# Column sums of a softmax moved from TensorE to additions by GpSimd and the DMA engines, heads written out, exponentials in three parts

### What is the reference?

```
x = x + _layernorm(_L0_attn_ref(_layernorm(x), w_qkv, w_o))      # x: 1 x 2048 x 256, 16 heads of 128
x = x + _layernorm(_L0_ffn_ref(_layernorm(x), w1, b1, w2, b2))   # ternary weights, 256 -> 1024 -> 256

# in _L0_attn_ref
scores = jnp.einsum('bhqd,bhkd->bhqk', q, k) / jnp.sqrt(jnp.float32(D_HEAD))
probs = jax.nn.softmax(scores, axis=-1)
values = jnp.einsum('bhqk,bhkd->bhkd', probs, v)
values = values.transpose(0, 2, 1, 3).reshape(b, s, N_HEADS * D_HEAD)
out = jnp.einsum('bsf,fh->bsh', values, w_o)
```

### Which lines change?

TensorE multiplies the exponentials of only two of the 16 units by `rinv` (in the last head eight). Seven units, the even ones, are scaled in place by ScalarE and added up by GpSimd in `pool_sum`; seven, the odd ones, are scaled by GpSimd and added up in `dma_sum` by DMAs with an addition. TensorE reads both sums once a head. The exponentials have seven SBUF buffers in place of two. `ps_c` is gone: the scores use six banks as a ring of three pairs, and one pair is lent once a head to the column sums and their turning. A unit has three exponentials: two of one bank and one of two banks, and so three row sums; VectorE adds and inverts them for two units at once. The high parts of queries and keys are now written by ScalarE and no longer by VectorE. GpSimd makes the feed-forward weights ternary in small parts of 256 columns, one a head, and keeps them in HBM until the feed-forward layers load them. The loop over heads is written out, so the order of the products between the scores can differ by unit.

The diff, cut to its core (of the removed lines, which the printed functions show, only a few are kept):

```diff
+    PAIR = 2 * BANK
+    PAIRS = 3
+    SUM_SLOT, TURN_SLOT = 3, 4
+    BUFS = 7
+    EXPS = 3
+    BY_ACT = [0, 2, 4, 6, 8, 10, 12]
+    BY_DMA = [1, 3, 5, 7, 9, 11, 13]
+    BY_PE = [14, 15]
+    BY_ACT_LAST = [0, 2, 4, 6]
+    BY_DMA_LAST = [1, 3, 5, 7]
+    BY_PE_LAST = list(range(8, UNITS))
+    SCALES = len(BY_ACT)
+    ADDS = SCALES - 1
...
+    def ring_pair(r, j):
+        return (2 * r + j + (1 if r > SUM_SLOT else 0)) % PAIRS
+    SUM_PAIR = (2 * SUM_SLOT + 2) % PAIRS
+    def buffer(h, u):
+        return (UNITS * h + u) % BUFS
...
-        ps_s = ctx.enter_context(nc.psum_tensor("ps_s", [P, BANKS + 1, BANK], F32))
-        ps_c = ctx.enter_context(nc.psum_tensor("ps_c", [P, BANK], F32))
+        ps_s = ctx.enter_context(nc.psum_tensor("ps_s", [P, 2 * PAIRS, BANK], F32))
...
+            def scale_unit(h, u):
+                i = BY_DMA.index(u)
+                pool.wait_ge(rinv_ready, sums_of_pair(h, u))
                 if i == 0:
...
+                    need(pool, dma_sum_read, h)
+                rows = probs[:, buffer(h, u), :]
+                pool.tensor_scalar(rows if i else dma_sum[:, :], rows, rinv[:, u % RING:u % RING + 1], 1.0,
+                                   ALU.mult, ALU.mult).then_inc(pool_scaled, 1)
+            def add_by_dma(h, u):
+                i = BY_DMA.index(u)
+                pool.wait_ge(pool_scaled, SCALES * h + i + 1)
+                if i > 1:
+                    pool.wait_ge(dma_added, 16 * (ADDS * h + i - 1))
+                pool.dma_start(dma_sum[:, :], probs[:, buffer(h, u), :], accum_op=ALU.add).then_inc(dma_added, 16)
+            def add_scaled(h, u):
+                i = BY_ACT.index(u)
+                pool.wait_ge(act_scaled, SCALES * h + i + 1)
+                need(pool, pool_added, ADDS * h + i - 1)
+                pool.tensor_tensor(pool_sum[:, :], probs[:, buffer(h, u), :], pool_sum[:, :], ALU.add).then_inc(pool_added, 1)
...
+            def head(h):
+                weights(h)
+                if h == 1:
+                    pool.wait_ge(thresholds, 3)
+                    quantise(1, 0, BANK, 0, 0)
+                    quantise(0, 0, QP, 1, 0)
+                elif 1 < h < LAST:
+                    m, i = h % 2, h // 2
+                    quantise(m, QP * (i + m), QP, h, i)
+                for u in by_dma(h):
+                    scale_unit(h, u)
+                    if u != BY_DMA[0]:
+                        add_by_dma(h, u)
+                        add_scaled(h, u - 1)
+            for h in range(HEADS):
+                head(h)
...
+            def scores(h, r, bank):
+                j = bank // 2
+                if r == SUM_SLOT + 2 and j == 0 and h > 0:
+                    pe.wait_ge(c_col_done, h)
+                else:
+                    n, of_pair = divmod(2 * UNITS * h + 2 * r + j - (2 if r == SUM_SLOT + 1 else 3), 2)
+                    if of_pair == 0:
+                        need(pe, exp_done, EXPS * n + bank % 2 + 1)
+                    elif bank % 2 == 0:
+                        need(pe, exp_done, EXPS * n + 3)
...
+            def sum_rows(bank, column, rows, start, stop):
                 for b in range(BANKS):
...
+                    ins = pe.matmul(bank[32 * b:32 * b + 1, :], column, rows[:, b * BANK:(b + 1) * BANK],
+                                    start=start, stop=stop)
+                return ins
+            def sum_pool_adds(h, bank, start, stop=False):
+                pe.wait_ge(pool_added, ADDS * h + len(by_act(h)) - 1)
+                return sum_rows(bank, ones[:, 0:1], pool_sum, start, stop).then_inc(pool_sum_read, 1)
+            def sum_dma_adds(h, bank, start, stop=False):
+                pe.wait_ge(dma_added, 16 * (ADDS * h + len(by_dma(h)) - 1))
+                return sum_rows(bank, ones[:, 0:1], dma_sum, start, stop).then_inc(dma_sum_read, 1)
+            def sum_unit(h, u, bank, start, stop=False):
+                pe.wait_ge(rinv_ready, sums_of_pair(h, u))
+                return sum_rows(bank, rinv[:, u % RING:u % RING + 1], probs[:, buffer(h, u), :], start, stop)
+            def column_sums(h):
+                pe.wait_ge(exp_done, EXPS * (UNITS * (h + 1) + SUM_SLOT))
+                sum_unit(h, 14, sum_bank, True).then_inc(c_added, 1)
+                sum_unit(h, 15, sum_bank, False).then_inc(c_added, 1)
+                sum_pool_adds(h, sum_bank, False)
+                sum_dma_adds(h, sum_bank, False, True)
...
+                if r == SUM_SLOT and bank == 3 and inner:
+                    column_sums(h - 1)
+                if r == TURN_SLOT and bank == 3 and inner:
                     turn_columns(h - 1)
...
+                if r == 4 and bank == 3:
+                    queries(h, 2)
...
+            def exp_pair(h, r, j):
+                if j == 0:
+                    act.wait_ge(max_ready, UNITS * h + r + 1)
+                    buffer_free(h, r)
+                for bank in range(2 - 2 * j):
+                    act.activation(probs[:, buffer(h, r), bank * BANK:(bank + 1) * BANK], score_bank(r, bank), ACT.Exp,
                                    bias=negmax[:, r % 2:r % 2 + 1], scale=1.0,
...
+                                   accum_out=rowsum[:, r % 4, bank:bank + 1]).then_inc(exp_done, 1)
+                if j == 1:
+                    act.activation(probs[:, buffer(h, r), PAIR:2 * PAIR], score_pair(r, 1), ACT.Exp,
+                                   bias=negmax[:, r % 2:r % 2 + 1], scale=1.0,
+                                   accum_out=rowsum[:, r % 4, 2:3]).then_inc(exp_done, 1)
+            def scale_unit(h, u):
+                act.wait_ge(rinv_ready, sums_of_pair(h, u))
+                if u == BY_ACT[0]:
+                    need(act, pool_sum_read, h)
+                rows = probs[:, buffer(h, u), :]
+                act.activation(rows if u else pool_sum[:, :], rows, ACT.Copy,
...
+            def row_sums(h, u):
+                pairs = sums_of_pair(h, u)
+                dve.wait_ge(exp_done, 2 * EXPS * pairs)
+                two = slice(u % 4, u % 4 + 2)
+                dve.tensor_reduce(total[:, two], rowsum[:, two, :], AX_X, ALU.add).then_inc(sum_step, 1)
+                dve.wait_ge(sum_step, pairs)
+                dve.reciprocal(rinv[:, u % RING:u % RING + 2], total[:, two]).then_inc(rinv_ready, 1)
...
-            def queries(h, c):
-                dve.wait_ge(q_ready, 4 * h + c + 1)
-                dve.tensor_scalar(q_hi[:, c % 2, :], ps_x[:, X_QUERIES, :], SCALE, None, ALU.mult).then_inc(q_hi_done, 1)
-                queries_lo(h, c)
```

More of the change, by code:

```diff
@@ L324, in _ @@
                 inverse_deviation(b, slice(b * BT, (b + 1) * BT))
-            split_query_key(0, 0)
+            split_keys(0)
+            split_queries(0)
             pool.wait_ge(xn_ready, XB)
             pool.memset(acc[:, :, :], 0.0).then_inc(acc_zeroed, 1)
[L329 to L364, removed]
@@ L406, in _ @@
[L406 to L419 removed]
+            split_keys(1)
@@ L616, in head, with others @@
-            def head(h, par, h0=False, last=False):
-                for r in range(UNITS):
-                    slot(h, par, r, h0, last)
-            head(0, 0, h0=True)
-            head(1, 1)
-            for it in range(1, HEADS // 2 - 1):
-                head(2 * it, 0)
-                head(2 * it + 1, 1)
-            head(LAST - 1, 0)
-            head(LAST, 1, last=True)
+            def others(h, r, bank):
+                inner, after = h > 0, h < LAST
+                if r == 0 and bank == 1:
+                    queries(h, 1)
+                if r == 1 and bank == 1 and after:
+                    keys(h + 1, 0)
+                if r == 2 and bank == 1 and inner:
+                    values(h - 1, 0)
+                if r == 3 and bank == 0 and after:
+                    keys(h + 1, 1)
+                if r == SUM_SLOT and bank == 3 and inner:
+                    column_sums(h - 1)
+                if r == TURN_SLOT and bank == 3 and inner:
+                    turn_columns(h - 1)
+                if r == 4 and bank == 3:
+                    queries(h, 2)
+                if r == 6 and bank == 1 and inner:
+                    output(h - 1, 0)
+                    output(h - 1, 1)
+                if r == 6 and bank == 3 and inner:
+                    values(h - 1, 1)
+                if r == 7 and bank == 3 and after:
+                    keys(h + 1, 2)
+                if r == 8 and bank == 1 and inner:
+                    output(h - 1, 2)
+                if r == 9 and bank == 0 and inner:
+                    output(h - 1, 3)
+                if r == 10 and bank == 0:
+                    queries(h, 3)
+                if r == 11 and bank == 1 and inner:
+                    values(h - 1, 2)
+                if r == 12 and bank == 0 and after:
+                    keys(h + 1, 3)
+                if r == 12 and bank == 3:
+                    if inner:
+                        output(h - 1, 4)
+                    else:
+                        bank_free("t", 0, 0)
```

(232 more changed lines are left out.)

534 lines of the change are left out of this document (247 added, 287 removed).

### What does the profiler show before the change?

The page is one execution under the profiler, slowest core; times in us unless marked ns, Lnnn a source line. Parts: engine busy times, 40 slices in busy tenths (PEclk is TensorE's granted clock), DMA queues, the critical chain, the costliest instruction groups (busy, mean ns, idle before and its releaser), DMA issues.

```text
span 1419.4 us, 20895 instructions
## 1 busy us (share of the span) xinstructions
PE 1376.0 (97%) x7282; PEld 1008.3 (71%) x7282; DVE 1179.5 (83%) x2661; ACT 984.0 (69%) x2336; POOL 689.0 (49%) x354
## 2 busy tenths in 40 slices
PE   5999999999999999999999999999999999997998
PEld 4667767777767777676777777777767677665988
DVE  7988889888888888888888888888888888777873
ACT  2787767686777777776768778686777777553443
POOL 4363526264453626263544535261635457981443
PEclk9999999999999999999999999999999999999999
DMA  3100000000000000000000000000000000010001
GB/s 100 54 15 8 9 1 16 0 9 8 8 9 8 9 8 9 1 9 7 8 9 8 9 8 9 1 15 1 8 9 8 1 23 8 23 45 16 23 17 36
DMA packets 16008, 20.33 MB, mean 14 GB/s; under 512 B 1440, under 2 KB 11808, under 8 KB 15904
## 3 DMA queue, kind: packets, MB, share of 16 engines
q1 hardware_dynamic: 15904, 19.01, 4.3%
HBM read 16.91 MB, written 2.10 MB: 13 GB/s over the span
## 4 chain that ended last, share of the span: by engine, by line
PE 90%; DVE 5%; issue 2%; ACT 1%; POOL 1%; DMA 0%; POOLq 0%; DVEq 0%; ACTq 0%
PE ps_s L468 53%; PE ps_x L468 25%; PE ps_c L525 10%; DVE qmax L926 2%; PE ps_c L533 1%; PE ps_s L558 1%; DVE stats L837 1%; ACT probs L738 1%; DVE tmp L849 0%; DVE probs L849 0%; POOL rstd L306 0%; POOL hid_lo L443 0%; DMA acc<-in_x 0%; ACT weighted L750 0%; PE ps_s L492 0%
## 5 line engine op out<-in xcount | busy, mean ns | idle before, releaser
L738 ACT ACTIVATE probs<-ps_s,negmax 128x512 f32<-128x512 f32 x1024 | 690.8, 687 | 328.1 <-DVE negmax L930 320.2
L926 DVE TENSOR_REDUCE qmax<-ps_s 128x1 f32<-128x512 f32 x1024 | 690.3, 687 | 159.4 <-PE ps_s L468 157.0
L392 POOL TENSOR_TENSOR weighted_sum<-weighted,weighted_sum 128x2048 f32<-128x2048 f32 x90 | 415.0, 4611 | 406.7 <-ACT weighted L750 295.6
L468 PE MATMUL ps_s<-k_hi,q_hi 128*128 128x512 f32 x1024 | 419.8, 410 | 0.3
L468 PE MATMUL ps_s<-k_hi,q_lo 128*128 128x512 f32 x1024 | 401.3, 392 | 0.0
L468 PE MATMUL ps_s<-k_lo,q_hi 128*128 128x512 f32 x1024 | 400.0, 391 | 0.0
L468 PEld LDWEIGHTS ps_s<-k_hi,q_hi 128*128 128x128 f32 x1024 | 191.6, 187 | 187.6 <-ACT probs L738 80.1
L468 PEld LDWEIGHTS ps_s<-k_hi,q_lo 128*128 128x128 f32 x1024 | 192.2, 188 | 44.2
L468 PEld LDWEIGHTS ps_s<-k_lo,q_hi 128*128 128x128 f32 x1024 | 192.6, 188 | 27.3
L738 ACT ACTIVATION_READ_ACCUMULATOR probs<-ps_s,negmax 128x1 f32 x1024 | 207.3, 202 | 0.0
L525 PE MATMUL ps_c<-probs,rinv 128*1 128x512 f32 x1208 | 157.3, 592 | 5.8 <-DVE rinv L938 5.8
(11 more groups left out here) (124 smaller groups left out, 1787.4 us busy)
## 6 DMA issues: line engine op xcount, KB each, us to landing
wqk_raw<-in_w_qk SPq DMA_DIRECT2D x16, 256.0 KB, 2.6
ffn_raw<-in_w SPq DMA_DIRECT2D x16, 256.0 KB, 3.0
acc<-in_x SPq DMA_DIRECT2D x4, 512.0 KB, 5.8
wv_raw<-in_w_v SPq DMA_DIRECT2D x16, 128.0 KB, 2.0
wo_raw<-in_w_o SPq DMA_DIRECT2D x16, 128.0 KB, 2.0
x_stage<-in_x SPq DMA_DIRECT2D x4, 512.0 KB, 4.7
out<-acc SPq DMA_DIRECT2D x8, 256.0 KB, 2.1
b<-in_b SPq DMA_DIRECT2D x1, 128.0 KB, 6.3
```

What stands on the lines that cost most here:

```text
L392: pool.tensor_tensor(weighted_sum[:, :], weighted[:, :], weighted_sum[:, :], ALU.add).then_inc(weighted_added, 1)
L468: ins = pe.matmul(ps, a, b, start=first and i == 0, stop=last and i == n - 1)
L738: act.activation(probs[:, r % 2, b * BANK:(b + 1) * BANK], ps_s[:, score_bank(r, b), :], ACT.Exp, bias=negmax[:, r % 2:r % 2 + 1], scale=1 ...
L926: dve.tensor_reduce(qmax[:, r % 2, bank:bank + 1], ps_s[:, score_bank(r, bank), :], AX_X, ALU.max).then_inc(qmax_done, 1)
```

### How fast was the old version?

| what | value |
|---|---|
| time, median of 3 runs | 1419.97 us (1419.51 to 1420.83) |
| the profiled execution: its time, its span | 1421.37 us, 1419.4 us |
| busy: PE, DVE, ACT, POOL | 97%, 83%, 69%, 49% |
| mean granted TensorE clock | 0.997 of full speed |
| chain that ended last: PE, DVE, issue, ACT | 90%, 5%, 2%, 1% |
| in that chain: PE L468 into ps_s, L468 into ps_x, L525 | 53%, 25%, 10% |
| a 512 KB load of x_stage, issue to landing | 4.7 us |

### What did the forecast say?

The prediction took TensorE to bound the kernel inside the heads, GpSimd close behind: a floor near 1320 us plus 25 us of waits made 1345 us, 8 times in 10 between 1318 and 1415 us.

### Faster or slower?

The kernel now needs 7.3% less time.

The changed kernel takes 1315.99 us (median of 4 runs, 1315.08 to 1318.51), where the kernel before takes 1419.93 us: a ratio of 0.927 with a 95% interval of 0.9254 to 0.9286. The profiled execution has a span of 1313.3 us at a mean granted clock of 0.998.

A forecast was written before the change was run, and what follows sets the result against it.

The forecast's parts named there:

- TensorE as the bound: Inside the heads: TensorE is busy all 88 us of a stretch, VectorE 76.1, ScalarE 66.2, GpSimd 41.9.
- The price of a sum: One-column sums on TensorE in the heads: 1.04 us each, so removing them takes 100 us from the chain.
- The waits: In the heads: column sums a little late and some waits for exponentials, 1 to 2 us a head, 25 us in all.
- 1320 us for TensorE's work: Floor of the whole kernel: about 72 us a head left for TensorE, so near 1320 us.
- GpSimd's scaling of 2048 columns: Seven units a head on GpSimd: four times the 512-column multiplication, 4.2 us each, 29 us.
- The strongest way to a slower kernel: GpSimd's scaling as tensor_scalar at 6.3 us: GpSimd needs 89 us a head, kernel near 1560 us; chance of slower 0.17.
- must land within two units: Six adding DMAs in a head: each 1 MB addition has about 9 us; a plain 512 KB load took 4.7.
- loses eight copies a head and is no rival: VectorE in the heads: eight copies fewer a head, so it does not compete with TensorE as bound; no time given.
- ScalarE at 64 us a head: ScalarE in the heads: gains the copies and a little scaling at 2.02 us a unit, about 64 us a head.

### Why the kernel became faster, and why the forecast was too high

**The main cause.** TensorE bounds the kernel inside the heads before and after, and the change takes six of ten one-column sums a head from it, in which TensorE multiplies 2048 columns of exponentials by a weight of one column; 96 in all. A head fell from 78.46 to 71.6 us. With 93 such sums put back into the changed kernel it took 1422.03 us, against 1419.93 before and 1315.99 after: 106 us for 93 sums, so the sums account for all of the gain.

**TensorE as the bound: right.** The forecast read this from a stretch in which it was busy 88 of 88 us, and it is busy 87.85 of 88 in the same stretch after. Busy time alone would be weak evidence, as a variant that was 25.5 us slower still had 87.35 of 88. What shows it is that sums put back cost their full time.

**The price of a sum, forecast at 1.04 us: too low by a tenth.** Measured, 1.14 us each, both from the length of a head and from the sums put back. The forecast took the busy time of the sum's own records. It missed that the twelve matmuls of scores behind a sum take 2.95 us in place of 2.72. Four sums in a row cost less, 0.89 us each, and pay this once. For 96 sums the correction is worth about 10 us. By the length of its pieces a head should have become about 1 us shorter still; pauses between score groups are a part of that, and the rest was not followed. The Trainium skill, on the page "TensorE: Matmul & The Clock Gate", section "Part 3: Packing small matmuls — row/col tiling", says that small matmuls in different column tiles run beside each other; the trace agrees, as eight records of 0.59 us each take 0.97 us together.

**The waits, forecast at 25 us: the step that failed.** The forecast was 1320 us for TensorE's work and 25 us of waits, and the kernel ended at 1316. Of the 29 us between, about 20 are waits that did not come and about 10 the price of a sum. Late sums and waits for exponentials were to cost 1 to 2 us a head. In the heads of the changed kernel TensorE's matmuls waited 5.4 us in all for exponentials, and never for the column sums made by GpSimd or by the DMAs. The price behind that step was GpSimd's scaling of 2048 columns, put at 4.2 us from four times a 512-column tensor_tensor. As a tensor_scalar with two multiplications, the second by 1.0, it took 2.0 us, so GpSimd was busy 67.8 of 88 us and not nearly all. With the scaling written as a tensor_tensor it took 3.85 us, GpSimd was busy 84.7 of 88 us, and the kernel took 1332.26 us, 16.3 more: the waits come when the price is near what was forecast for it, and they are then somewhat smaller than forecast. The Trainium skill, "GPSIMD Engine Reference", section "Elementwise — side-by-side cycle accounting", puts a tensor_tensor addition of 2048 fp32 columns at 4497 ns and ascribes it to two inputs sharing the read port. The trace agrees on the size, with 4.67 us for the addition. The number of such inputs does not explain the scaling: it has one, and took 2.0 us with two multiplications and 5.67 us with one.

**The strongest way to a slower kernel, 1560 us at 6.3 us a scaling: a real one, and near in size.** With one multiplication in place of two in GpSimd's scaling, the same instruction otherwise, the scaling took 5.67 us, GpSimd was busy 85 of 88 us, and the kernel took 1524.14 us, 7% slower than before. Whether the change won or lost hung on this form of one instruction, and no row of the profile before has the form that was used; a comparison in the one-operation form, 1.57 us for 512 columns, was there.

**Each 1 MB addition by DMA "must land within two units": it did**, in 7.0 us of about 9. That was a bound and not a price. Only once GpSimd was slower did TensorE wait for it: 6.0 us in all with 3.85 us a scaling, 11.6 with 5.67.

**VectorE "loses eight copies a head and is no rival": right of the kernel after, and too short.** That it lost them mattered. With the high parts of queries and keys copied by VectorE again the kernel took 1341.47 us, 25.5 us more, though VectorE was busy only 78.1 of 88 us. The copies stand in one queue with the maxima of the scores, so VectorE was done later with the PSUM banks of the products: TensorE's matmuls waited 3.1 us for low parts of queries and 3.8 us for those of values, where the kernel after has no such waits in the heads. With four exponentials in place of three it took 1322.69 us, 6.7 us more, and with both 1344.36 us. The forecast had no term for the exponential over two banks, 1.12 us in place of 2 x 0.69; it put ScalarE at 64 us a head, and by its 73.1 us in 88 that is 59.5. So about a quarter of the gain could be had only since these parts came along. Of themselves they bring nothing, as the kernel with 93 sums put back shows: at TensorE's old load the kernel is no faster than before.

**What stays open.** The six PSUM banks as a ring, the seven buffers of exponentials and the position of each product were not undone one by one, so it isn't known how much of the gain each of them secures. How the 25.5 us of the copies divide between product banks that came free late and score banks that did is open too. Nor was the cause of the two speeds of GpSimd's tensor_scalar looked into, only their sizes.

### What carries over to other kernels?

Where one engine is busy for all of a stretch, price the work that leaves it by the length of its period with and without it, and include what the operation does to the one behind it. Then price each engine that takes the work over in the very form of the instruction that the new code has: prices from other forms, 4.2 and 6.3 us, stood against 2.0 us here. An engine that is busy 89% of the time can still cost the bound one 25 us, if its queue puts other work in front of what releases buffers.

### What was unexpected in the hardware?

- GpSimd's tensor_scalar on 128 x 2048 float32, in place, with a factor for each partition: 2.0 us with two multiplications (the second by 1.0), 5.67 us with one. As a tensor_tensor with the factor broadcast: 3.85 us.
- A matmul group of 128 columns of weights directly behind a one-column one took 0.23 us longer (2.95 against 2.72 us for twelve matmuls).
- The queue with the additions by DMA, 97.5 of its 101.7 MB from SBUF to SBUF beside all engines, took 37.8% of the DMA engines' time. VectorE's maxima took 686 ns after and 687 before, ScalarE's exponentials 689 and 687: they show no slowing by that traffic.
